# Three stages' layers in ten steps inside the loop of products, gathers released four units apart, weights in a buffer of their own

**Profiler page.** The page is one execution under the profiler, slowest core; times in us unless marked ns, Lnnn a source line. Parts: engine busy times, 40 slices in busy tenths (PEclk is TensorE's granted clock), DMA queues, the critical chain, the costliest instruction groups (busy, mean ns, idle before and its releaser), DMA issues.

```text
span 434.5 us, 10124 instructions
## 1 busy us (share of the span) xinstructions
PE 428.0 (99%) x4308; PEld 285.4 (66%) x4308; DVE 300.2 (69%) x300; ACT 70.9 (16%) x154; POOL 232.2 (53%) x249
## 2 busy tenths in 40 slices
PE   8998999999999999999999999999999999999997
PEld 6665676666667776666767776666667777754442
DVE  4677777788787777787787777787788778850000
ACT  1131111011211101112201110112111010101121
POOL 4777777777777666666766666667666000000000
DMA  7455354441111111111211111111151000000000
GB/s 249 128 174 139 93 164 128 125 113 26 41 42 26 37 25 24 35 26 23 42 38 23 35 25 23 35 26 39 32 180 35 5 2 14 2 2 1 0 2 0
DMA packets 16513, 23.62 MB, mean 54 GB/s; under 512 B 5778, under 2 KB 9618, under 8 KB 16340
## 3 DMA queue, kind: packets, MB, share of 16 engines
q1 hardware_dynamic: 8080, 14.72, 11.2%
q0 software_dynamic: 7808, 8.01, 9.4%
q10 hardware_dynamic: 580, 0.23, 0.2%
HBM read 20.85 MB, written 0.00 MB: 48 GB/s over the span
## 4 chain that ended last, share of the span: by engine, by line
PE 88%; POOL 7%; issue 2%; DMA 2%; ACT 0%
PE kp L572 48%; PE z_ps L589 25%; POOL raw L399 7%; PE kp L610 6%; PE tr_ps L556 5%; PE kp L616 3%; DMA ids_sb<-in_ids 1%; DMA raw<-in_tbl,ids_sb 1%; PE kp L623 0%; ACT prod L461 0%
## 5 line engine op out<-in xcount | busy, mean ns | idle before, releaser
L509 DVE TENSOR_TENSOR prod<-kp,pair 128x1024 f32<-128x1024 f32 x224 | 260.0, 1216 | 81.6 <-PE kp L572 81.6
L399 POOL DMA_INDIRECT raw<-in_tbl,ids_sb x244 | 231.7, 950 | 103.6 <-issue 64.9
L572 PE MATMUL kp<-pair,k_sb 64*128 64x256 f32 x1984 | 233.6, 384 | 0.0
L572 PEld LDWEIGHTS kp<-pair,k_sb 64*128 64x128 f32 x1984 | 184.5, 186 | 34.9 <-DVE prod L509 7.0
L589 PE MATMUL z_ps<-prod,ones_sel 128*32 128x256 f32 x1984 | 120.3, 382 | 0.0
L589 PEld LDWEIGHTS z_ps<-prod,ones_sel 128*32 128x32 f32 x1984 | 58.0, 109 | 53.2 <-DVE prod L509 14.2
L417 ACT ACTIVATE pair<-tr_ps 128x256 f32<-128x256 f32 x63 | 24.1, 383 | 232.7 <-PE tr_ps L556 221.8
L556 PEld LDWEIGHTS tr_ps<-ident,raw 128*128 128x128 f32 x122 | 12.3, 140 | 27.1 <-issue 27.1
L519 DVE TENSOR_TENSOR prod<-kp,pair 128x512 f32<-128x512 f32 x48 | 30.0, 679 | 0.0
L556 PE MATMUL tr_ps<-ident,raw 128*128 128x128 f32 x122 | 26.6, 299 | 2.6 <-DMA raw<-in_tbl,ids_sb 2.6
L610 PE MATMUL kp<-z_sb,k_sb 128*128 128x512 f32 x64 | 28.0, 595 | 0.0
(11 more groups left out here) (15 smaller groups left out, 20.2 us busy)
## 6 DMA issues: line engine op xcount, KB each, us to landing
k_sb<-in_kd SPq DMA_DIRECT2D x14, 512.0 KB, 3.7
raw<-in_tbl,ids_sb POOLq DMA_INDIRECT x244
pair<-pair SPq DMA_DIRECT2D x32, 64.0 KB
k_sb<-in_small SPq DMA_DIRECT2D x6, 256.0 KB, 6.8
k_sb<-in_w SPq DMA_DIRECT2D x1, 1024.0 KB
hot_ids_sb<-in_hot_ids SPq DMA_DIRECT2D x3, 256.0 KB, 6.5
k_sb<-in_kd SPq DMA_DIRECT2D x3, 256.0 KB, 5.1
z_sb<-in_dense SPq DMA_DIRECT2D x1, 512.0 KB
```

Source lines behind the costliest of these rows:

```text
L399: nc.gpsimd.indirect_dma_start(raw[:, r % RAW_RING, i, n, :], None, tables[f], bass.IndirectOffsetOnAxis(ap=ids_sb[:, 2 * b + i, f:f + 1], ...
L509: nc.vector.tensor_tensor(prod[:, u % PROD_RING, :, :].rearrange("p q (i n) -> p (q i) n", i=UNIT_SLOTS), kp[u % KP_RING][:, :, :].rearran ...
L572: last = nc.tensor.matmul(kp[u % KP_RING][:, q, i * WIDTH:(i + 1) * WIDTH], k_sb[rows, x, :], pair[rows, group_place(st, owner // 2), :], ...
```

**Old kernel.**

| what | value |
|---|---|
| time, median of 3 runs | 436.8 us (436.67 to 436.97) |
| the profiled execution's own time | 436.29 us |
| span of the profile | 434.5 us |
| TensorE matmuls (PE) busy | 428.0 us, 99% |
| VectorE (DVE) busy | 300.2 us, 69% |
| GpSimd (POOL) busy | 232.2 us, 53% |
| ScalarE (ACT) busy | 70.9 us, 16% |
| chain that ended last | PE 88%, POOL 7%, issue 2%, DMA 2% |

**Task.**

```python
# 1024 rows, 32 fields, embedding 64; all float32
e = stack([tbl_f[ids[:, f]] for f in range(32)], axis=1)     # 1024 x 32 x 64
p, q = e[:, ROW], e[:, COL]                                   # the 496 pairs of fields
kp = einsum('bpj,ipj->bpi', p, kernel)                        # kernel 64 x 496 x 64
z = sum(kp * q, axis=-1)                                      # 1024 x 496
h = concatenate([z, dense_ctx], axis=1)                       # 1024 x 512
h = maximum(h @ W_top1 + b_top1, 0)                           # 512 -> 512
h = maximum(h @ W_top2 + b_top2, 0)                           # 512 -> 256
y = h @ W_top3                                                # 256 -> 1
```

**Change tried.** The layers are now computed for each stage's 256 columns by themselves, in four steps a stage: two of layer 1 (two 128-wide parts each), one of layer 2, one of layer 3. Ten of the sixteen steps, all of stages 0 and 1 and layer 1 of stage 2, run inside the loop of units, each directly behind the sums of a batch and before the transpose and products of that unit; two more stand before the last sum and four behind it. The weights have buffers of their own and are loaded at unit 48 instead of in the last stage. From unit 27 on, a gather is released at least four units behind the one before.

```diff
+WEIGHTS_AT = 48
+EVEN, EVEN_FROM = 4, 27
...
+MLP = [(layer, st, n) for st in range(len(STAGES)) for layer, n in ((1, 0), (1, 2), (2, 0), (3, 0))]
+EARLY_AT = [73, 81, 89, 97, 135, 143, 151, 159, 197, 205]
...
+def release_units():
+    out = []
+    for r in range(len(GATHER)):
+        u = TRANSPOSE_AT[EVENT_OF[r - RAW_RING]] if r >= RAW_RING else 0
+        out.append(max(u, out[-1] + EVEN) if u >= EVEN_FROM else u)
+    return out
...
+        w1_sb = sb("w1_sb", [P, FC, HID1])
+        w2_sb = sb("w2_sb", [P, N1, HID2])
+        h1_sb = sb("h1_sb", [P, N1, WIDTH])
...
-        h2_sb = prod[:, 4:6, :, :]
-        y_sb = prod[:, 6, 0, :]
+        h2_sb = z_sb[:, 1:1 + N2, :]
+        y_sb = z_sb[0:1, 0, :]
...
+        def mlp_ps(i):
+            return kp[(EARLY_AT[i] + 1 if i < len(EARLY_AT) else UNITS + i - len(EARLY_AT)) % KP_RING]
...
-                if st == LAST and s == W_SLOTS:
+                if u == WEIGHTS_AT:
                     sp.wait_ge(kp_done, u)
...
+                if r >= RAW_RING and RELEASE[r] > TRANSPOSE_AT[EVENT_OF[r - RAW_RING]]:
+                    pool.wait_ge(kp_done, RELEASE[r])
...
+            def mlp_step_out(i):
...
+                act.wait_ge(mlp_done, i + 1)
+                if layer == 1:
+                    for q in range(2):
+                        last = nc.scalar.activation(h1_sb[:, n + q, :], src[:, q, 0:WIDTH], ACT.Relu,
+                                                    bias=b1_sb[:, n + q:n + q + 1])
...
+                if u in EARLY_AT:
+                    mlp_step_out(EARLY_AT.index(u))
                 for e in events_at(u):
                     evacuate(e)
...
             def products(u):
...
+                if u - 1 in EARLY_AT:
+                    pe.wait_ge(mlp_out, EARLY_AT.index(u - 1) + 1)
...
             def mlp_step(i):
...
+                if i < len(EARLY_AT):
+                    pe.wait_ge(prod_done, EARLY_AT[i] + 1 - KP_RING + 1)
...
-                        last = nc.tensor.matmul(dst[:, 0, :], w1_sb[:, c, n * P:(n + 1) * P],
-                                                z_sb[:, c, h * ROWS:(h + 1) * ROWS],
-                                                start=(c == 0), stop=(c == FC - 1))
+                        for q in range(2):
+                            last = nc.tensor.matmul(dst[:, q, 0:WIDTH], w1_sb[:, c, (n + q) * P:(n + q + 1) * P],
+                                                    z_sb[:, c, columns], start=(c == 0), stop=(c == FC - 1))
...
             for u in range(UNITS):
+                if u in EARLY_AT:
+                    mlp_step(EARLY_AT.index(u))
                 for e in events_at(u):
                     transpose_event(e)
                 products(u)
...
-            mlp_step(0)
+            for i in range(len(EARLY_AT), len(MLP) - 4):
+                mlp_step(i)
             reductions(len(BATCHES) - 1)
-            for i in range(1, len(MLP)):
+            for i in range(len(MLP) - 4, len(MLP)):
                 mlp_step(i)
```

More of the change, by code:

```diff
@@ L216, with sums_before, mlp_at @@
            for u in range(UNITS) for s in unit_slots(u) for tile in SLOT[s] for g in groups_of(tile))
+def sums_before(u):
+    return u > 0 and BATCH_OF[u - 1] > 0 and u - 1 == summed_behind(BATCH_OF[u - 1] - 1)
+MLP = [(layer, st, n) for st in range(len(STAGES)) for layer, n in ((1, 0), (1, 2), (2, 0), (3, 0))]
+EARLY_AT = [73, 81, 89, 97, 135, 143, 151, 159, 197, 205]
+assert all(sums_before(u) and u > unit_at(st + 1, 0) + BATCH_UNITS[0] for u, (layer, st, n) in zip(EARLY_AT, MLP))
+def mlp_at(layer, st, n):
+    return MLP.index((layer, st, n))
+def release_units():
[4 more added lines that the diff above has]
+    return out
+RELEASE = release_units()
 def events_at(u):
@@ L378, in _ @@
                     load_k(K_LOAD_AT[s] + K_AHEAD)
-                if st == LAST and s == W_SLOTS:
+                if u == WEIGHTS_AT:
                     sp.wait_ge(kp_done, u)
-                    sp.dma_start(w1_sb, w1).then_inc(weights_in, 16)
-                    sp.dma_start(w2_sb, w2).then_inc(weights_in, 16)
+                    sp.dma_start(w1_sb[:, :, :], w1).then_inc(weights_in, 16)
+                    sp.dma_start(w2_sb[:, :, :], w2).then_inc(weights_in, 16)
                     sp.dma_start(w3_sb[:, :, :], w3).then_inc(weights_in, 16)
@@ L431, in mix_copies @@
                                      ACT.Copy).then_inc(mixed_copied, 1)
+            def mlp_step_out(i):
+                layer, st, n = MLP[i]
+                src = mlp_ps(i)
+                columns = slice(st * WIDTH, (st + 1) * WIDTH)
+                if i == 0:
+                    act.wait_ge(weights_in, 5 * 16)
+                act.wait_ge(mlp_done, i + 1)
[3 more added lines that the diff above has]
+                                                    bias=b1_sb[:, n + q:n + q + 1])
+                elif layer == 2:
+                    for q in range(2):
+                        last = nc.scalar.activation(h2_sb[:, q, columns], src[:, q, 0:WIDTH], ACT.Relu,
+                                                    bias=b2_sb[:, q:q + 1])
+                else:
+                    last = nc.scalar.activation(y_sb[:, columns], src[0:1, 0, 0:WIDTH], ACT.Copy)
+                last.then_inc(mlp_out, 1)
             def features_out(st, c):
@@ L445, in _ @@
                     mix_copies(st, m)
[L446 to L461, removed]
+            for i in range(len(EARLY_AT), len(MLP)):
+                mlp_step_out(i)
             act.wait_ge(mlp_out, len(MLP))
-            act.dma_start(out, y_sb[0:64:32, :]).then_inc(y_stored, 16)
+            act.dma_start(out.rearrange("h r -> (h r)").rearrange("(o b) -> o b", o=1), y_sb).then_inc(y_stored, 16)
             act.wait_ge(y_stored, 16)
@@ L596, in mlp_step @@
             def mlp_step(i):
[L597 to L600, removed]
+                layer, st, n = MLP[i]
+                dst = mlp_ps(i)
+                columns = slice(st * WIDTH, (st + 1) * WIDTH)
+                if i == 0:
+                    pe.wait_ge(weights_in, 5 * 16)
+                if i < len(EARLY_AT):
+                    pe.wait_ge(prod_done, EARLY_AT[i] + 1 - KP_RING + 1)
+                elif i - len(EARLY_AT) < KP_RING:
+                    pe.wait_ge(prod_done, UNITS + i - len(EARLY_AT) - KP_RING + 1)
                 else:
                     pe.wait_ge(mlp_out, i - KP_RING + 1)
-                dst = kp[(UNITS + i) % KP_RING]
                 if layer == 1:
@@ L606, in mlp_step @@
                         if c < FC - 1:
-                            pe.wait_ge(z_out, (after - 1) * (FC - 1) + c + 1)
+                            pe.wait_ge(z_out, st * (FC - 1) + c + 1)
                         else:
-                            pe.wait_ge(z_last, after)
-                        last = nc.tensor.matmul(dst[:, 0, :], w1_sb[:, c, n * P:(n + 1) * P],
-                                                z_sb[:, c, h * ROWS:(h + 1) * ROWS],
-                                                start=(c == 0), stop=(c == FC - 1))
+                            pe.wait_ge(z_last, st + 1)
@@ L613, in mlp_step @@
+                        for q in range(2):
+                            last = nc.tensor.matmul(dst[:, q, 0:WIDTH], w1_sb[:, c, (n + q) * P:(n + q + 1) * P],
+                                                    z_sb[:, c, columns], start=(c == 0), stop=(c == FC - 1))
                 elif layer == 2:
                     for c in range(N1):
-                        pe.wait_ge(mlp_out, mlp_at(1, h, c) + 1)
-                        last = nc.tensor.matmul(dst[:, 0, :], w2_sb[:, c, n * P:(n + 1) * P], h1_sb[:, h, c, :],
-                                                start=(c == 0), stop=(c == N1 - 1))
+                        pe.wait_ge(mlp_out, mlp_at(1, st, c // 2 * 2) + 1)
@@ L618, in mlp_step @@
+                        for q in range(2):
+                            last = nc.tensor.matmul(dst[:, q, 0:WIDTH], w2_sb[:, c, q * P:(q + 1) * P], h1_sb[:, c, :],
+                                                    start=(c == 0), stop=(c == N1 - 1))
                 else:
+                    pe.wait_ge(mlp_out, mlp_at(2, st, 0) + 1)
                     for c in range(N2):
[L621 to L625, removed]
+                        last = nc.tensor.matmul(dst[0:32, 0, 0:WIDTH], w3_sb[:, c, :], h2_sb[:, c, columns],
+                                                start=(c == 0), stop=(c == N2 - 1))
@@ L634, in _ @@
                     reductions(b - 1)
-            pe.wait_ge(weights_in, 5 * 16)
-            mlp_step(0)
+            for i in range(len(EARLY_AT), len(MLP) - 4):
+                mlp_step(i)
             reductions(len(BATCHES) - 1)
-            for i in range(1, len(MLP)):
+            for i in range(len(MLP) - 4, len(MLP)):
                 mlp_step(i)
```

**Estimate beforehand.** The prediction took TensorE to bound the kernel, without a gap in the loop: 30.7 us added to the loop less 25.7 saved in the tail, net 5 us slower. It forecast 441.5 us, range 438 to 444.5.

**Effect.** New time over old: 1.0088, so slower.

| what | before | after |
|---|---|---|
| time, median | 436.46 us (435.83 to 436.97, 10 runs) | 440.11 us (439.36 to 442.89, 9 runs) |
| the profiled execution's own time | 436.29 us | 440.59 us |
| span of the profile | 434.5 us | 438.8 us |
| tail, from the end of the last sums inside the loop to the span's end | 47.2 us | 21.2 us |

The changed kernel is slower, by less than 1% but clear of the noise: ratio 1.0088, 95% interval 1.007 to 1.0106. That is 3.65 us on the medians and 4.3 us between the two profiled executions. TensorE's granted clock is 1.0 in both profiles, the full 2.4 GHz.

What follows compares the result with a forecast made beforehand.

Steps and rivals of the forecast that it cites:

- the forecast loss of 5 us: Whole kernel: 30.7 us added in the loop less 25.7 saved in the tail, 5 us slower; chance of slower 0.85.
- Work put into the loop lengthens it; I see no gap: Steady loop: TensorE passes from sums to transpose to products without a gap, so added work lengthens it unless filling one.
- a stall by ScalarE's copies: Loop: ScalarE's copies lie behind the transpose and one unit's products and should not stall TensorE.
- the rival of the prediction: Loop: switches hide VectorE waits of 0.3 us a batch, so steps use lost time; about 435 us, chance of faster 0.10.
- The loop takes over 30.7 us: Loop: eight steps of 3.43 us and two of 0.86, 29.2 us, plus switching, make 30.7 us.
- the switching between kinds of matmul: Loop: some 0.15 us for each of ten inserted steps, read from 3.63 us for eight records.
- 25.7 us are saved in the tail: Tail: shrinks from 47.2 to 21.5 us as three quarters of the layers leave it, saving 25.7.
- The two waits of about 1.0 us: Tail: TensorE waits twice, about 1.0 us each, where the layer after needs ScalarE's two copies of 0.383 us.
- from the last record to the end: End of the tail: 2.6 us from the last record to the end, against 2.8 behind L623 in the kernel before.
- what is left for switching: Tail: about 0.5 us for switching.
- Layer 3 costs twice as much: Layer 3: costs twice as much as before, since its two halves no longer share the array.
- The gathers and the weights give nothing: Behind unit 27: evenly released gathers and earlier weights change no wait of TensorE and give nothing.

**Why the prediction was right, and where its terms were off.**

The forecast was slower, 441.5 us with a range of 438 to 444.5; it came to 440.11. The direction and the mechanism held; the forecast loss of 5 us was 1.3 too large, against 3.65 on the medians. (On the 436.8 us then known, 5 more would be 441.8, not 441.5; the difference is small.)

**The main cause.** TensorE works without a gap in the loop, so moving layer matmuls from the tail into it moves time without saving any: the ten steps added 29.7 us to the loop, and the tail became 26.0 us shorter. The difference, 3.7 us, is what the narrower steps cost: layer 3 no longer shares the array between two halves of the batch (3.6 us in all, 1.86 before), and twice TensorE waits 1.0 us for ScalarE in the tail. With layer 3 of all stages done in one last step, which takes away that doubled work and one of the two waits, the kernel came to 437.25 us, 1.0007 times the kernel before, with the other eight steps still in the loop.

**"Work put into the loop lengthens it; I see no gap."** Right. A round of the loop (products of four units, sums, transpose) lasts 5.89 us; with a step of 16 records it lasts 9.38 and with one of 4 records 6.73, where these records alone are worth 3.43 and 0.86; nothing is left for a stall by ScalarE's copies, which the forecast had put at nothing. Cutting the eight large steps to a quarter gave back 20.7 us of span for 96 records of 0.2145 us, 20.6 in all; so the rival of the prediction, that the steps run in time lost to waits for VectorE, is out. Doing all steps behind the loop instead made the kernel slower still (442.79 us), so their place in the loop is not what harms.

**"The loop takes over 30.7 us."** Measured 29.7; the rounds give 8 x 3.49 + 2 x 0.84 = 29.6. The term that was off is the switching between kinds of matmul, put at 0.15 us for each of ten steps. The row it was read from, 3.63 us for eight records of 0.429, shows 0.20, and it shows one side only. In the loop a step of layer 1 does last longer than its records (3.56 us from its start to the transpose's, for 3.43), but the transpose behind it, of the same 128x128 shape, then needs 0.31 instead of 0.37 from its start to the products'; and layer 3, 32 columns wide like the sums ahead of it, adds 0.84 us for 0.86 of records. The Trainium skill, page TensorEngine Tiling (Array Packing), section Tiling Modes, says that a change of tiling mode drains TensorE while a change of tile alone does not; the trace agrees, with 0.06 us net for a step of a new shape and none for one of the same shape.

**"25.7 us are saved in the tail."** Measured 47.25 - 21.25 = 26.0. The two waits of about 1.0 us came as forecast (421.21 to 422.22, and 434.68 to 435.68 in the changed kernel's tail). Two smaller terms were off and partly cancelled: from the last record to the end it is 2.1 us, not 2.6, and what is left for switching and a slower layer 3 is 0.7, not 0.5.

**"Layer 3 costs twice as much."** Right: 0.84 twice in the loop, about 0.9 and 1.04 in the tail, 3.6 us against 1.86 before. Before, its 8 records of 512 columns took 1.86 us where 8 records of layer 1 take 3.43, so the two halves ran side by side. In one step with four column groups, 16 records of 256 columns took 1.10 us. The Trainium skill, page TensorE: Matmul & The Clock Gate, Part 3 on packing small matmuls, says that matmuls in different column groups run at the same time; the trace agrees, 1.10 us for four groups against 1.04 for one.

**"The gathers and the weights give nothing."** Right. From the sums just ahead of unit 27, where the new release begins, to the tail the kernel with the gathers released as before took 357.31 us and the changed one 357.32. With all layer steps behind the loop, but the early weights and the even release kept, that stretch took 327.60 us, as in the kernel before.

The sum of what changed is then: layer 3 by itself +1.7, two waits +2.0, switching of eight steps 8 x 0.06 = +0.5, and 2.1 instead of 2.8 us from the last record to the end, -0.7: 3.5 us, against 3.65 on the medians and 3.7 between the two profiles from unit 27 on. The other 0.6 of the 4.3 us between the profiles lie ahead of unit 27, where the two kernels do the same work: these sums start at 59.65 us before and at 60.23 after. Over the six profiles, of the two kernels and the four experiments, they start between 59.41 and 60.23 us, so this part looks like scatter of the start, not like the change's; TensorE's waits for gathers in that stretch vary from 2.3 to 3.9 us.

**What to carry to other kernels.**

When the engine that sets the end shows no gap, take its matmul records before and after and multiply by the spacing of one: here moving them was worth nothing, and the time changed by their sharing of the array, by the waits between them and, least, by switching. Before cutting a chain of small layers into narrower steps, look at what shared the array and what stood between two dependent steps; here a last layer of few columns was best done once, for all stages side by side. What a switch of tile shape costs depends on the neighbours: a step next to work of its own shape cost 0.06 us net or nothing, where one side alone suggested 0.20.

**What the runs showed of the hardware that was not expected.**

The store of the result (4 KB) stands with 0.50 us in the queue's record when it comes from one partition, as in the changed kernel, and with 1.07 and 1.08 us when it comes from two or four (the kernel before, and the one with layer 3 in one step). From the end of ScalarE's last copy to the span's end it is 1.7 us in the first case, 2.2 and 2.1 in the others. The shape of the last copy differs too (1, 64 and 128 partitions), and no run changed the store alone, so the cause stays open.

ScalarE's Relu with a bias took 470 ns for 256 columns from PSUM, its copy 383; two Relus back to back still took only 0.85 us.
